# A decoder layer on eight cores: plain float32 products in place of high and low parts, one running scan, other orders

## The chip, the cores and the metric

The kernel runs on the 8 cores of one Trainium2 chip. Two cores share one batch row: each core computes the whole sequence's keys and values and half of the queries, and no core talks to another. The metric is the device time of the slowest core, in microseconds (us); lower is better. The engines are TensorE (PE in the profile, with PEld for its weight loads), VectorE (DVE), ScalarE (ACT), GpSimd (POOL) and SyncE (SP), which here only issues the DMAs.

## The reference

Everything is float32: x is (4, 1024, 256), the context (4, 77, 256). Three residual blocks follow each other:

```
x = x + attn(layernorm(x))     # Q, K, inv = linear maps; fwd = (Q V_b) * cumsum(K W_b)
                               # inv = cumsum(invK V_b) * (invQ W_b); tri = (Q V_t) * cumsum(K W_t) * (z X_t)
                               # ((fwd + a inv) U_b + a tri U_t + counts * bias) / counts @ WO
x = x + xattn(layernorm(x))    # causal softmax attention over 1024 + 77 context rows,
                               # out = (1 - alpha) * hidden + alpha * h_tilde, alpha = sigmoid(hidden gate_w + gate_b)
x = x + ffn(layernorm(x))      # fp4(x) @ fp4(w_gate), fp4(w_up); silu * up; fp4(h) @ fp4(w_down)
```

`fp4` divides each block of 16 numbers by a sixth of its largest magnitude, rounds to the FP4 grid and multiplies back. Weights and activations both go through it, so the float32 products must be exact enough not to move a number over a rounding edge.

## The kernel before

Tokens lie in eight tiles of 128 rows (`TILES`), in four pairs: tile 2s+1 of a pair is the core's own, tile 2s the other core's. The features (256) are two blocks of 128 (`KD`). The program is written out by hand for each engine: every engine executes its list of named steps from top to bottom, and semaphores tie the lists together. Nothing reorders them.

The stages: (1) layer norm 1, tiles turned by TensorE (`turn_xn`), folded projection weights (`make_inner`, `make_proj_w`); (2) `project(h, t)`: four products of up to 128 rows and 512 columns for each half h of the tokens; `scan` (cumulative sums with a reset at every tile, line 1354), `pair_sums_of`, `carry_on`, `offsets_of` (lines 1364, 1373, 1380, 1381) which join the tiles' sums, `bilinear`/`others` (line 1388) and `trilinear` (line 1403) on VectorE, `add_ranks` (line 414) on GpSimd; (3) `make_y` (line 1031 the mixing, line 1033 the bias times the token count, one row deep), x1, norm 2; (4) `gate`, `queries`, `logits`, softmax, `turn_prob`, `values`; (5) the mixture of attention and hidden state (`mix_slot` on VectorE, `gate_mixed`, `x2_slot` and `add_hid` on GpSimd, lines 435, 440, 430); (6) FP4 of x, `gate_up`, silu, FP4 of h, `turn_h`, `down` for four slots s, the output of each stored by one DMA.

Beside these runs the FP4 rounding of 12 pieces of the weights (`w_maxima` to `w_rescaled`): GpSimd scales, adds and subtracts a rounding number, and for pieces 0 to 4 also rescales (line 461); VectorE rescales pieces 5 to 11 (line 1534). VectorE turns each piece (line 1547).

The projections, the gate, the queries, the logits and `gate_up` are taken as three fp32r products (lines 934, 935, 936): ScalarE copies an operand to fp32r (its high part, line 609), VectorE subtracts that from the whole (its low part, line 1272), and TensorE adds high x high, low x high and high x low. The other products (`make_y`, `values`, `down`, the small weights) are plain float32; each of these shows as two matmul records in the trace, transposes as one.

Of the kernel before, what the change touches and what calls it, by code (L numbers as in the profile page):

```python
# [23 lines left out]
P = 128  # L24
# [44 lines left out]
GATE_UP_PIECES = 8  # L69
POOL_PIECES = 5  # L70
# [8 lines left out]
def decoder_layer(nc):  # L79
# [23 lines left out]
    with ExitStack() as ctx:  # L103
# [31 lines left out]
        woT = room(KD * D).rearrange("p (k n) -> p k n", k=KD)
        ub = room(KD * 2 * R).rearrange("p (k n) -> p k n", k=KD)
        att_in = room(4 * KD * D).rearrange("p (w k n) -> p w k n", w=4, k=KD)
        qw, kw, kwT, gwT = (att_in[:, w] for w in range(4))
        ctxT = room(KD * C).rearrange("p (k n) -> p k n", k=KD)
        kctx = room(KD * C).rearrange("p (k n) -> p k n", k=KD)  # L140
        assert at[0] <= 8 * I
        ffn_rows = early[:, 0:8 * I].rearrange("p (a u n) -> p a u n", a=4, u=2)
        sg, hh, hy, ht = (ffn_rows[:, a] for a in range(4))

# [4 lines left out]
        early_parts = [sb(n, [P, KD * (7 * R + 2 * D)], F32R) for n in ("early_high", "early_low")]  # L149
        proj_h, proj_l = (by_k(t[:, 0:KD * 7 * R]) for t in early_parts)  # L150
        att_h, att_l = (by_k(t[:, KD * 7 * R:KD * (7 * R + D)]) for t in early_parts)
        gwT_h, gwT_l = (by_k(t[:, KD * (7 * R + D):KD * (7 * R + 2 * D)]) for t in early_parts)
        xqT_h, xqT_l = (t[:, 0:PAIRS * KD * P].rearrange("p (s k n) -> p s k n", s=PAIRS, k=KD) for t in early_parts)
        att = sb("att", [P, KD, D])
        ctx_keys = sb("ctx_keys", [P, KD, CW])
        ctx_keys_h, ctx_keys_l = (sb(n, [P, KD, CW], F32R) for n in ("ctx_keys_h", "ctx_keys_l"))
        out_w = sb("out_w", [P, D])
        bias_row = sb("bias_row", [1, D])
        bias_cols = sb("bias_cols", [P, 2 * KD])
# [6 lines left out]
        shift1 = sb("shift1", [P, PAIRS])  # L166

        nrm = sb("nrm", [P, TILES, D])
        nT = [sb(n, [P, KD * S], F32R) for n in ("nT_high_parts", "nT_low_parts")]
        nT_h, nT_l = (by_k(t[:, :]) for t in nT)  # L170

        by_rank = sb("by_rank", [P, 10 * HTOK])
        sums = by_rank[:, 0:4 * HTOK].rearrange("p (h w n) -> p h w n", h=2, w=2)
        fwd = by_rank[:, 4 * HTOK:6 * HTOK].rearrange("p (h n) -> p h n", h=2)
        invz = by_rank[:, 6 * HTOK:8 * HTOK].rearrange("p (h n) -> p h n", h=2)
        ranks = by_rank[:, 8 * HTOK:10 * HTOK]
        hq = by_rank[:, 0:2 * IW].rearrange("p (u n) -> p u n", u=2)
        xh, xy, xu = (by_rank[:, (4 * HTOK + 2 * i * D):(4 * HTOK + 2 * (i + 1) * D)].rearrange("p (u n) -> p u n", u=2) for i in range(3))
        rounders = by_rank[:, 8 * HTOK:10 * HTOK].bitcast(BF16)
        h_rounder = rounders[:, 0:2 * I].rearrange("p (u n) -> p u n", u=2)  # L180
        x_rounder = rounders[:, 2 * I:2 * I + 2 * D].rearrange("p (u n) -> p u n", u=2)
        pair_sums = sb("pair_sums", [P, 2, 2, 2])
        carry = sb("carry", [P, 2, PAIRS + 1])
        offsets = sb("offsets", [P, 2, 2, HALF])
        powers_in, powers, shift2 = (sb(n, [P, 2, TILES]) for n in ("powers_in", "powers", "shift2"))
        gate_scale = sb("gate_scale", [P, 2, PAIRS])
# [3 lines left out]
        q_h, q_l = (sb(n, [P, KD, PAIRS * P], F32R) for n in ("q_h", "q_l"))  # L190
# [4 lines left out]
        inv_row, count_row = prob[0:1, 0, 0:S], prob[0:1, 1, 0:S]  # L195
# [74 lines left out]
        def own(s):  # L270
            return 2 * s + 1
# [1667 lines left out]
```

## Time and profile before

| | |
|---|---|
| median of 3 runs | 144.41 us (144.31 to 145.12) |
| span of the profiled core | 143.0 us (spans of the eight cores 137.7 to 143.0) |
| engines busy | PE 119.2, DVE 115.5, POOL 92.8, ACT 67.7 us |
| last matmul begun / ended | 137.60 / 140.43 us |

The profile gives its execution by the cores' spans only, so the time that goes with it is taken as the median, 144.41, which is 1.4 us more than the slowest span. All starts below count from the span's start on core 4, the slowest. A busy PE is pipelined: the pace of its matmuls is read from start to start, not from a record's own length.

### The profile page before, as it was taken

How to read it: one execution, taken by the hardware profiler on the slowest of the kernel's cores; microseconds unless marked ns; L12 is line 12 of the kernel's file. 1: busy time of each engine (PE TensorE's matmuls, PEld its weight loads, DVE VectorE, ACT ScalarE, POOL GpSimd, SP SyncE). 2: the span in 40 equal slices, each digit the busy share in tenths (PEclk: the TensorE clock that was granted, in tenths of full speed). 3: DMA queues.
4: the chain of work that ended last, by engine and by line, in shares of the span. 5: the costliest groups of instructions: out<-in, count | busy, mean ns of one | idle time of the engine just before them, and what ended most of it. 6: DMA issues, size and time to landing. Idle time of an engine off the chain costs nothing.

```text
span 143.0 us, 1924 instructions; the slowest of 8 cores (137.7 to 143.0 us)
## 1 busy us (share of the span) xinstructions
PE 119.2 (83%) x514; PEld 89.1 (62%) x514; DVE 115.5 (81%) x326; ACT 67.7 (47%) x159; POOL 92.8 (65%) x125
## 2 busy tenths in 40 slices
PE   4339899998599999899899986792899996499892
PEld 1039675574244864699699864680688674388771
DVE  0274999999999947478999999998939999978811
ACT  3024664521320053337798785374454757228420
POOL 5060349577645386279969968996975999485620
PEclk9999999999855577558999999999559999879999
DMA  3699995000000000000000000000000000001111
GB/s 94 156 360 330 319 308 190 0 0 0 5 0 2 0 2 0 0 2 5 0 0 0 0 0 0 0 5 0 2 0 0 0 0 0 0 0 44 37 37 37
DMA packets 3366, 6.91 MB, mean 48 GB/s; under 512 B 461, under 2 KB 1946, under 8 KB 3228
## 3 DMA queue, kind: packets, MB, share of 16 engines
q1 hardware_dynamic: 3356, 6.80, 15.1%
q8 instruction: 4, 0.07, 0.2%
q14 instruction: 6, 0.05, 0.1%
HBM read 6.27 MB, written 0.52 MB: 48 GB/s over the span
## 4 chain that ended last, share of the span: by engine, by line
DVE 38%; PE 36%; issue 9%; DMA 5%; POOL 4%; ACT 4%; SPq 1%; POOLq 0%; DVEq 0%; ACTq 0%
DMA early<-rank_weights 5%; PE ps L1174 5%; PE ps L1033 5%; PE ps L1031 5%; PE ps L934 4%; PE ps L936 3%; PE ps L935 3%; DVE by_rank L1403 3%; DVE w_scales L1519 3%; PE ps L1001 3%; DVE nT_low_parts L1272 2%; DVE w_turned L1547 2%; PE ps L959 2%; DVE gate_up_low L1272 2%; DVE nbias L1464 2%
## 5 line engine op out<-in xcount | busy, mean ns | idle before, releaser
L1174 PE MATMUL ps<-wd,hqT 128*128 128x256 f32 x48 | 13.0, 428 | 2.9 <-issue 2.3
L445 POOL TENSOR_TENSOR raw<-raw,w_scales 128x352 f32<-128x352 f32 (+1 forms) x12 | 9.9, 835 | 8.4 <-DVE w_scales L1528 6.8
L1174 PEld LDWEIGHTS ps<-wd,hqT 128*128 128x128 f32 x48 | 10.0, 214 | 5.4 <-issue 2.8
L934 PE MATMUL ps<-gate_up_high,early_high 128*128 128x512 f32 (+1 forms) x24 | 10.9, 454 | 2.5 <-DVE early_low L1272 2.5
L450 POOL TENSOR_TENSOR raw<-raw,w_rounder 128x352 f32<-128x352 f32 (+1 forms) x12 | 11.3, 952 | 1.2 <-ACT w_rounder L609 1.2
L455 POOL TENSOR_TENSOR raw<-raw,w_rounder 128x352 f32<-128x352 f32 (+1 forms) x12 | 12.0, 1006 | 0.1
L488 POOL TENSOR_TENSOR early<-early,by_rank 128x256 f32<-128x256 f32 (+2 forms) x8 | 7.7, 974 | 5.2 <-ACT by_rank L609 5.2
L736 ACT ACTIVATE w_rounder<-raw 128x352 bf16<-128x352 f32 (+1 forms) x12 | 6.0, 499 | 10.3 <-POOL raw L455 5.6
L420 POOL TENSOR_TENSOR powers<-powers_in,minus_half 128x2 f32<-128x2 f32 x8 | 5.4, 694 | 8.0 <-DVE powers_in L1427 8.0
L935 PE MATMUL ps<-gate_up_low,early_high 128*128 128x512 f32 (+1 forms) x24 | 10.0, 417 | 0.0
L936 PE MATMUL ps<-gate_up_high,early_low 128*128 128x512 f32 (+1 forms) x24 | 10.0, 416 | 0.0
L1277 DVE BATCH_NORM_STATS2 st<-X 128x6 f32<-128x256 f32 x8 | 2.9, 418 | 8.6 <-DMA X<-x_tiles 8.5
L1031 PE MATMUL ps<-out_w,by_rank 128*128 128x256 f32 x16 | 7.9, 589 | 2.2 <-DVE by_rank L1403 2.2
L934 PE MATMUL ps<-nT_high_parts,early_high 128*128 128x512 f32 (+2 forms) x24 | 9.3, 388 | 0.1
L1124 PE MATMUL ps<-V,probT 128*128 128x256 f32 x40 | 9.3, 379 | 0.0
L936 PE MATMUL ps<-nT_high_parts,early_low 128*128 128x512 f32 (+2 forms) x24 | 9.0, 377 | 0.0
L935 PE MATMUL ps<-nT_low_parts,early_high 128*128 128x512 f32 (+2 forms) x24 | 9.0, 377 | 0.0
L391 POOL TENSOR_TENSOR rstd<-var_eps,minus_half 128x2 f32<-128x2 f32 x4 | 2.7, 703 | 9.2 <-DVE var_eps L1288 9.2
L1124 PEld LDWEIGHTS ps<-V,probT 128*128 128x128 f32 x40 | 7.6, 189 | 1.1
L1033 PE MATMUL ps<-bias_row,prob 1*128 1x256 f32 x16 | 7.9, 584 | 0.0
L959 PE MATMUL ps<-ident,nrm 128*128 128x128 f32 x32 | 6.9, 370 | 1.0 <-ACT nrm L667 1.0
L934 PEld LDWEIGHTS ps<-gate_up_high,early_high 128*128 128x128 f32 x24 | 5.2, 216 | 3.8 <-DVE early_low L1272 3.1
(172 smaller groups left out, 380.6 us busy)
## 6 DMA issues: line engine op xcount, KB each, us to landing
raw<-ffn_weights SPq DMA_DIRECT2D x2, 704.0 KB, 11.8
early<-attention_weights SPq DMA_DIRECT2D x1, 1024.0 KB, 10.3
raw<-ffn_weights SPq DMA_DIRECT2D x1, 768.0 KB, 14.7
X<-x_tiles SPq DMA_DIRECT2D x2, 256.0 KB, 5.8
early<-wk_wq SPq DMA_DIRECT2D x1, 512.0 KB, 6.0
X<-x_tiles SPq DMA_DIRECT2D x1, 512.0 KB, 8.4
y_tiles<-X SPq DMA_DIRECT2D x4, 128.0 KB, 1.8
early<-winv SPq DMA_DIRECT2D x1, 256.0 KB, 5.9
```

Source lines behind the costliest of these rows:

```text
L445: g.tensor_tensor(blocks(r), blocks(r), wide(piece_scales(3, q)), ALU.mult).then_inc(w_scaled, 1)
L450: g.tensor_tensor(r, r, m, ALU.add).then_inc(w_added, 1)
L455: g.tensor_tensor(r, r, m, ALU.subtract).then_inc(w_rounded, 1)
L488: g.tensor_tensor(h_part(ht, s, c), h_part(hy, s, c), h_part(h_rounder, s, c), ALU.add).then_inc(h_added, 1)
L934: mm(o, wh, mh, start=start, stop=False, **kw)
L935: mm(o, wh, ml, start=False, stop=False, **kw)
L936: return mm(o, wl, mh, start=False, stop=stop, **kw)
L959: last = turn(ps[:, bank, (k * 2 + t) * P:(k * 2 + t + 1) * P], nrm[:, 2 * p + t, k * P:(k + 1) * P], ident[:])
L1031: mm(o, ranks[:, t * P:(t + 1) * P], out_w[:], start=True, stop=False)
L1033: mm(o, count_row[:, t * P:(t + 1) * P], bias_row[:], start=False, stop=True).then_inc(y_made, 1)
L1124: last = mm(ps[:, PV_BANK, 0:D], probT[:, s % 2, m, :], V[:, m - 1, :], start=False, stop=(m == 2 * s + 2))
L1174: last = mm(ps[:, DOWN_BANK, 0:D], hqT[:, s % 2, k * P:(k + 1) * P], wd[:, k * D:(k + 1) * D], start=(k == 0), stop=(k == KI - 1))
```

## The change

- The three fp32r products of the projections, gate, queries, logits and `gate_up` become one plain float32 product. The copies to high parts become plain copies on ScalarE; all low parts on VectorE (and one on GpSimd) are gone, and so are the copies `weights_high` of the turned weights.
- The scan of the second half starts from the first half's last sum; the resets, pair sums and carries are gone, and each offset is one small `tensor_scalar`. `products` writes into PSUM for the first factor; `add_ranks` moves from GpSimd to VectorE.
- The bias of y is an fp32r product of 128 rows, with counts and the bias in a high and a low row (`counts_copy`, `bias_low_row`), in place of a plain product one row deep.
- The two powers of a pair are one GpSimd instruction, four instead of eight. FP4 steps of the weights on VectorE and ScalarE take two pieces at once (`JOINTS`); all twelve pieces are rescaled by GpSimd.
- The mixture (`gate_mixed`, `x2_slot`) runs on VectorE in PSUM; `add_hidden` is one ScalarE activation. The scales of h lie in PSUM (`TABLE_BANK`). Slots take turns in two PSUM banks for `down`.
- Every engine's list is written in a new order. DMAs: the inverse counts load ahead of the second half of x, and a row of counts twice behind it, after a wait on a GpSimd memset.

```diff
             def project(h, t):
-                pe.wait_ge(xnT_low, 2 * h + 2)
-                pe.wait_ge(proj_w_l, KD)
+                pe.wait_ge(xnT_copied, 2 * h + 2)
+                pe.wait_ge(proj_copied, KD)
...
-                    last = mm_parts(ps[0:m, 4 * h + t, :], (proj_h[:, k, w], proj_l[:, k, w]),
-                                    (nT_h[:, k, c], nT_l[:, k, c]), start=(k == 0), stop=(k == KD - 1))
+                    last = mm(ps[0:m, 4 * h + t, :], proj[:, k, t * P:t * P + m], nT[:, k, half_cols(h)],
+                              start=(k == 0), stop=(k == KD - 1))
...
+            def spread_inverse_counts(h):
+                pe.wait_ge(in_inv_row, 16)
...
+                mm(ps[R:2 * R, 4 * h + F_BANK + 1, :], ones_row[:], inv_row[:, half_cols(h)], start=True, stop=True).then_inc(inv_spread, 1)
...
             def scan(h, w):
-                v.tensor_tensor_scan(sums[:, h, w, :], reset[:], ps[:, 4 * h + 2 * w, :], 0.0, ALU.mult, ALU.add).then_inc(scanned, 1)
+                v.tensor_tensor_scan(sums[:, w, 1 + h * HTOK:1 + (h + 1) * HTOK], ones_col[:].broadcast_to([P, HTOK]), ps[:, 4 * h + w, :],
+                                     start, ALU.mult, ALU.add).then_inc(scanned, 1)
...
             def trilinear(h):
-                v.tensor_tensor(ranks[R:2 * R, h * HTOK:(h + 1) * HTOK], fwd[R:2 * R, h, :], invz[R:2 * R, h, :],
+                v.tensor_tensor(ranks[R:2 * R, half_cols(h)], ps[R:2 * R, 4 * h + F_BANK, :], invz[R:2 * R, h, :],
                                 ALU.mult).then_inc(ranks_multiplied, 1)
+            def add_ranks(h):
+                v.tensor_tensor(ranks[0:R, half_cols(h)], ps[0:R, 4 * h + F_BANK, :], invz[0:R, h, :],
+                                ALU.add).then_inc(ranks_added, 1)
...
             def mix_slot(s):
-                v.scalar_tensor_tensor(hid[:, s, :], ps[:, PV_BANK, 0:D], rinv[:, s:s + 1], hid[:, s, :], ALU.mult, ALU.subtract).then_inc(mixed, 1)
+                v.scalar_tensor_tensor(pv(), pv(), rinv[:, s:s + 1], hid[:, s, :], ALU.mult, ALU.subtract).then_inc(mixed, 1)
+            def gate_mixed(s):
+                v.scalar_tensor_tensor(pv(), th[:, s, :], 1.0, pv(), ALU.add, ALU.mult).then_inc(gated, 1)
```

On VectorE, around the first half's products, stands before (nT_low_parts is a low part, w_scales the weights' FP4 scales, by_rank the sums, products and ranks):

```order
L1272 TENSOR_TENSOR nT_low_parts<-ps,nT_high_parts 128x2x256
L1373 TENSOR_TENSOR carry<-carry,pair_sums 128x1 x2
L1519 TENSOR_REDUCE w_scales<-raw 128x22
L1380 SCALAR_TENSOR_TENSOR offsets<-by_rank,cols,carry 128x2
L1381 SCALAR_TENSOR_TENSOR offsets<-by_rank,cols,carry 128x2
...
L1388 SCALAR_TENSOR_TENSOR by_rank<-by_rank,offsets,ps 128x128 x8
L1528 RECIPROCAL w_scales<-w_scales 128x22
L1403 TENSOR_TENSOR by_rank<-by_rank 64x512
L1354 SCALAR_TENSOR_TENSOR by_rank<-reset,ps 128x512 x2
```

and now (sums are the running sums, invz the second product, ranks the result of both halves):

```order
L1275 TENSOR_SCALAR offsets<-sums,cols 128x2 x2
L1417 RECIPROCAL w_scales<-w_scales 128x44
L1249 TENSOR_TENSOR bias_rows<-ps,bias_rows 32x256
L1287 SCALAR_TENSOR_TENSOR ps<-sums,offsets,ps 128x128 x4
L1407 TENSOR_REDUCE w_scales<-raw 128x44
L1287 SCALAR_TENSOR_TENSOR invz<-sums,offsets,ps 128x128 x4
L1293 TENSOR_TENSOR ranks<-ps,invz 64x512
L1417 RECIPROCAL w_scales<-w_scales 128x44
L1266 SCALAR_TENSOR_TENSOR sums<-ones_col,sums,ps 128x512
L1298 TENSOR_TENSOR ranks<-ps,invz 64x512
```

The low part and the carries are gone, the scan of the second half has moved in front of the last instruction that y waits for, and `add_ranks` is a VectorE instruction (line 1298).

On TensorE, after the projections, stands before (L1031 and L1033 are y, L1001 and L1018 small weights, L959 transposes):

```order
L1010 MATMUL ps<-early 128x77 x4
L1031 MATMUL ps<-out_w,by_rank 128x256
L1033 MATMUL ps<-bias_row,prob 128x256
L1001 MATMUL ps<-early 128x256 x4
L1018 MATMUL ps<-early 128x77 x4
L959 MATMUL ps<-ident,nrm 128x128 x8
```

and now (L921 is `project`, L975 and L976 are y, L942 `make_att`, L897 transposes):

```order
L921 MATMUL ps<-nT,proj 128x512 x2
L975 MATMUL ps<-out_w,ranks 128x256
L976 MATMUL ps<-bias_rows,counts 128x256
L921 MATMUL ps<-nT,proj 64x512 x2
L942 MATMUL ps<-att_in 128x256 x4
L952 MATMUL ps<-ctxT,att_in 128x77 x4
L897 MATMUL ps<-ident,nrm 128x128 x4
L960 MATMUL ps<-xu,att_in 128x77 x4
```

The first half's y stands between the second half's projections, `make_att` and `make_kctx` behind them, and the first transposes of norm 2 ahead of the second half's y.

## Rows read from the trace of the kernel before

**Rows 1.** The page: busy time of the engines, and the chain that ended last.
```profile
PE 119.2 (83%) x514; PEld 89.1 (62%) x514; DVE 115.5 (81%) x326; ACT 67.7 (47%) x159; POOL 92.8 (65%) x125
DVE 38%; PE 36%; issue 9%; DMA 5%; POOL 4%; ACT 4%; SPq 1%; POOLq 0%; DVEq 0%; ACTq 0%
```
**Rows 2.** Spans and mean granted clock of two cores.
```profile
core 1: 137.7 us, clock 0.938
core 4: 143.0 us, clock 0.881
```
**Rows 3.** TensorE by time: start, length, line, out<-in, count [idle before, releaser].
```profile
18.61 0.47 PE L934 MATMUL ps<-nT_high_parts,early_high 128*128 128x512 f32 x1
20.75 0.39 PE L934 MATMUL ps<-nT_high_parts,early_high 128*128 128x512 f32 x1
20.98 0.39 PE L935 MATMUL ps<-nT_low_parts,early_high 128*128 128x512 f32 x1
24.27 1.07 PE L980 MATMUL ps<-prob,ones_row 1*64 1x512 f32 x2
...
37.51 0.67 PE L1031 MATMUL ps<-out_w,by_rank 128*128 128x256 f32 x2 [2.25 <-DVE by_rank L1403]
42.42 1.22 PE L1033 MATMUL ps<-bias_row,prob 1*128 1x256 f32 x2
43.57 1.22 PE L1031 MATMUL ps<-out_w,by_rank 128*128 128x256 f32 x2
52.76 0.70 PE L1031 MATMUL ps<-out_w,by_rank 128*128 128x256 f32 x2
53.39 0.69 PE L1033 MATMUL ps<-bias_row,prob 1*128 1x256 f32 x2
57.38 1.97 PE L959 MATMUL ps<-ident,nrm 128*128 128x128 f32 x8
72.17 0.28 PE L935 MATMUL ps<-early_low,nT_high_parts 128*128 128x256 f32 x1
72.29 0.28 PE L936 MATMUL ps<-early_high,nT_low_parts 128*128 128x256 f32 x1
82.40 0.28 PE L1092 MATMUL ps<-mask,ident 128*128 128x256 bf16 x1
100.55 0.80 PE L934 MATMUL ps<-gate_up_high,early_high 128*128 128x512 f32 x1 [2.33 <-DVE early_low L1272]
107.35 0.34 PE L936 MATMUL ps<-gate_up_high,early_low 128*128 128x384 f32 x1
137.60 2.83 PE L1174 MATMUL ps<-wd,hqT 128*128 128x256 f32 x12
```
**Rows 4.** Granted clock: the page's 40 slices in tenths, then two stretches with each engine's busy time and PEclk.
```profile
PEclk9999999999855577558999999999559999879999
...
42.00:44.00 2.00, 2.00 (x5) 0.93 (x4) 2.00 (x10) 0.99 (x2) 0.03 (x1) 0.50 0.00 0
52.00:54.00 2.00, 2.00 (x7) 0.88 (x6) 0.45 (x2) 1.03 (x3) 1.96 (x3) 0.98 0.00 0
```
**Rows 5.** VectorE groups by form: busy, mean ns, idle before.
```profile
L1403 DVE TENSOR_TENSOR by_rank<-by_rank 64x512 f32<-64x512 f32 x2 | 6.4, 3176 | 0.1
L1272 DVE TENSOR_TENSOR nT_low_parts<-ps,nT_high_parts 128x512 fp32r<-128x512 f32 x8 | 5.4, 678 | 2.3 <-ACT nT_high_parts L609 2.3
L1272 DVE TENSOR_TENSOR gate_up_low<-w_turned,gate_up_high 128x352 fp32r<-128x352 f32 x8 | 5.4, 682 | 0.0
L1534 DVE TENSOR_TENSOR raw<-raw,w_scales 128x384 f32<-128x384 f32 x4 | 4.2, 1054 | 0.0
L1475 DVE SCALAR_TENSOR_TENSOR hid<-ps,rinv,hid 128x256 f32<-128x256 f32 x4 | 1.8, 452 | 0.0
L1272 DVE TENSOR_TENSOR early_low<-att,early_high 128x512 fp32r<-128x512 f32 x1 | 0.7, 678 | 0.0
```
**Rows 6.** GpSimd: the groups whose number changes.
```profile
L461 POOL TENSOR_TENSOR raw<-raw,w_scales 128x352 f32<-128x352 f32 x5 | 4.3, 873 | 0.0
L435 POOL TENSOR_TENSOR hid<-hid,th 128x256 f32<-128x256 f32 x4 | 3.6, 890 | 1.2 <-DVE hid L1475 1.2
L455 POOL TENSOR_TENSOR raw<-raw,w_rounder 128x384 f32<-128x384 f32 x4 | 4.4, 1121 | 0.1
```

More of the change, by code:

```diff
@@ L168, in decoder_layer @@
         nrm = sb("nrm", [P, TILES, D])
[L169 to L186, printed above, removed]
+        nT = sb("nT", [P, KD, S])
+        sums = sb("sums", [P, 2, S + 1])
+        offsets = sb("offsets", [P, 2, PAIRS, 2])
+        invz = sb("invz", [P, 2, HTOK])
+        ranks = sb("ranks", [P, S])
+        powers_in, powers, shift2 = (sb(n, [P, PAIRS, 2, 2]) for n in ("powers_in", "powers", "shift2"))
+        gate_scale = sb("gate_scale", [P, PAIRS])
+        one_more = sb("one_more", [P, PAIRS])
         V = sb("V", [P, TILES, D])
@@ L1383, in products @@
-            def products(h, w, out, done):
-                ve.wait_ge(projected, 4 * h + 2 * w + 2)
-                ve.wait_ge(offsets_made, (2 * h + w) * 2 + 2)
-                for i in range(HALF):
-                    c = slice(i * P, (i + 1) * P)
-                    last = v.scalar_tensor_tensor(out[:, h, c], sums[:, h, w, c], offsets[:, h, w, i:i + 1], ps[:, 4 * h + 2 * w + 1, c],
-                                                  ALU.add, ALU.mult)
-                last.then_inc(done, 1)
@@ new lines, in offsets_of, with products @@
+            def offsets_of(h, w):
+                ve.wait_ge(scanned, 2 * h + w + 1)
+                ve.wait_ge(in_cols, 16)
+                for s in range(2 * h, 2 * h + 2):
+                    ends = sums[:, w, 2 * s * P:2 * (s + 1) * P + 1]
+                    v.tensor_scalar(offsets[:, w, s, :], ends[:, 0::2 * P], ends[:, P:P + 1], col(COL_OWN_EARLIER), ALU.subtract,
+                                    ALU.mult).then_inc(offsets_made, 1)
+            def products(h, w):
+                ve.wait_ge(projected, 4 * h + 3 + w)
+                ve.wait_ge(offsets_made, 4 * h + 2 * w + 2)
+                if w == 1:
+                    ve.wait_ge(inv_spread, h + 1)
+                factor = ps[:, 4 * h + F_BANK + w, :]
+                for i in range(HALF):
+                    t, c = h * HALF + i, slice(i * P, (i + 1) * P)
+                    out = invz[:, h, c] if w else factor[:, c]
+                    last = v.scalar_tensor_tensor(out, sums[:, w, 1 + t * P:1 + (t + 1) * P], offsets[:, w, t // 2, 1 - t % 2:2 - t % 2],
+                                                  factor[:, c], ALU.add, ALU.mult)
+                last.then_inc(products_made, 1)
```

1407 lines of the change are left out of this document (621 added, 786 removed).

## Prediction

> **What bounds the kernel now.** I read the page first. TensorE and VectorE are both busy for four fifths of the span, and the chain that ended last is divided between them, 36% and 38% [rows 1]. Neither is the bound alone: the chain changes sides, so it has to be followed by time. The cores' spans come next: core 4 takes 143.0 us at a mean granted clock of 0.881, core 1 takes 137.7 at 0.938 [rows 2], so some 5 us of the metric are TensorE's clock. Then TensorE by time [rows 3], for its pace and for what it waited on:
>
> - fp32r, 512 columns: 20.75 to 20.98, 0.23 us. Three of them are 0.69. At 256 columns 0.12 (72.17 to 72.29), three 0.36.
> - Plain float32, 256 columns, is two records: 12 records of `down` in 2.83 us, 0.236 each, 0.47 a product.
> - y: a mixing product takes 0.63 (52.76 to 53.39) at the clock of 2.4 GHz, and 1.15 (42.42 to 43.57) at 1.2 GHz, where the granted clock is 0.50 [rows 4]. Its one-row bias product costs as much.
>
> TensorE waits twice for VectorE: 2.25 us until 37.51 for the product of line 1403, and 2.33 until 100.55 for a low part. Line 1403 is telling: 64x512 elements take 3.18 us on the mean [rows 5], against 0.68 for 128x512 elements of line 1272 that come from PSUM. GpSimd works on SBUF beside it.
>
> **TensorE pays for the change.** One plain product replaces three fp32r ones. For 512 columns no row shows a plain product of full depth. The two nearest bound it: twice the 256-column product less what fp32r saves by length (0.47 x 0.23/0.12 = 0.90), and the one-row product of line 980, 2 records in 1.07. I take 0.90, since its weights are as deep; both ends lie above 0.69. There are 16 projections of 512 columns, 16 products of 256 in gate and queries, and logits and `gate_up` come to 10 and 22 times 512 columns: 48 x 0.21 + 16 x 0.11 = 11.8 us more, at the high end 48 x 0.38 + 1.8 = 20. This is the part that a count of instructions (three become one) hides. The bias of y gives some back: a tile of y falls from 1.26 to 0.47 + 0.12 = 0.59, eight tiles 5.4 us at full clock, more on core 4, which made half of them at 0.50. TensorE is some 6 us busier than before at equal clock.
>
> **VectorE gains much more.** Gone are the low parts, 5.4 + 5.4 us for sixteen [rows 5] and an estimated 5 for the smaller ones; seven rescaled pieces (4 x 1.05, the three smaller ones 1.9 more by their size); the excess of line 1403 (6.4 against four instructions of an estimated 0.6 with `add_ranks`, so 4.0); carries, pair sums and long offsets, an estimated 4. Added are eight mixture instructions like line 1475, 8 x 0.45 = 3.6. That is 26 us less of 115.5. VectorE stops being a bound, and what comes in its place is TensorE in the second half.
>
> The move of the first factor to PSUM is where I expect line 1403's excess to go. A row for a 64x512 product with one side in PSUM is missing; 0.68 for 128x512 bounds it above, and the excess could stay only if GpSimd were not its cause (3.2 us each then, kept for the range). The Trainium skill (SBUF — State Buffer, Who interferes with whom) says that a VectorE instruction with two SBUF inputs and a GpSimd instruction that reads SBUF exclude each other for their whole length, and one with a single SBUF input does not. The 3.18 against 0.68 agrees with that.
>
> The scales of h now lie in PSUM, so 8 `h_scaled`, 8 `rescaled_h` and 16 small ones read or write it. The rows price that at nothing: line 1272 takes 678 ns with an input from PSUM and 678 without [rows 5]. The Trainium skill (VectorE: DVE Perf Modes, The TRN2 errata) gives PSUM sources 62 cycles more than SBUF ones, an estimated 2 us over the 32; the equal rows speak against it and the sum goes without.
>
> **GpSimd.** Seven more rescales at 0.87 (6.1) against four of lines 435, 440 and 430 each (3.6 for the first, an estimated 10 for all), four powers and two `add_ranks`. It is lighter, but the rescales of pieces 5 to 7 now stand ahead of `gate_up(0, 0)` on it, and those of 8 to 11 ahead of x of slot 1.
>
> **The path, by checkpoints on core 4.** I followed the four new lists in order at the prices above.
> 1. `project(0, 0)` starts at 18.61 before. The projection weights no longer wait for low parts, but `spread_inverse_counts` (1.0 us, and its DMA) is moved ahead of the first transposes and `counts_copy` (1024 columns) sits on ScalarE between the two projection copies. I put the start at 18.4: no gain.
> 2. First ranks: VectorE ends line 1403 at 37.4 before. Now scan, offsets, scan, offsets wait on projections that end at 20.2, 22.6, 27.0 and 28.8; two sets of products, two short `trilinear`/`add_ranks` and the next scan end at 33.0. y starts at 33.4 instead of 37.5, 4.1 earlier.
> 3. y of all tiles ends at 57.4 before. Now VectorE ends the second half's ranks at 45.2, and y of pair 3 ends at 49.3: 8.1 earlier. The rest of that gain is y's lower price and its rise to full pace.
> 4. Logits of slot 3 end at 82.6 before, now at 74.3: 22.9 us of TensorE work from 49.3 and an estimated 2.1 of waits. 8.3 earlier; the missing low parts between transposes, queries and logits are paid out again in plain products.
> 5. `gate_up(0, 2)` ends at 107.7 before. TensorE waited for low parts and the FP4 chain of x, and then ran at 1.2 GHz. Now 17.1 us of work follow 74.3 (17 transposes of P at 0.12, 21 products of V at 0.47, 4.9 for `gate_up`), end 91.7: 16.0 earlier. This is the largest single step.
> 6. The last `down` ends at 140.4 before. Behind 91.7 stand three `gate_up` slots of 4.9 (3.8 before), 24 transposes of h and 6 of x (3.6), and 24 products of `down` at 0.47 (11.3): 29.7, and an estimated 3.5 of waiting for the last slot's FP4 chain. That ends at 124.9, 15.5 earlier.
>
> From the last matmul to the end of the span 2.6 us remain as before (137.60 + 2.83 to 143.0): a span of 127.5. I add 2.5 for the clock: the lists leave TensorE idle for about 3 us before the first transposes of norm 2, like the 2.25 us before 37.51, after which the clock fell to 0.50 [rows 3, 4]; at 1.2 GHz the five us of work behind it cost up to 5 more, and half of that lies beside VectorE. That is 130.0, and with the 1.4 us that the median lies above the span 131.4.
>
> **Rivals.**
> - **GpSimd becomes the bound.** It must end 24 steps on pieces 6 to 11 and the FP4 steps of x before `gate_up` of slot 1. For it: I have it busy almost without a gap from 44 to 87 us, and line 455 costs 1.12 where I count about 0.95 on the mean [rows 6]; 35 instructions by 0.2 are 7 us, 138. Against it: `gate_mixed`, `x2_slot` and `add_hid` are gone from there, and VectorE's two-input instructions that would lock it are fewer.
> - **TensorE holds the lower clock (the slower side).** From 49 us on TensorE is the path, so each us of its work at 1.2 GHz now costs a whole one. Before, core 4 shows seven slices of 3.6 us at 0.5 and partial ones beside them [rows 4], an estimated 33 us; as much again on the path would be 16 us of work done twice as slowly, 129 + 16 = 145. It decides at about 15 us. For it: y, all plain float32, ran at 0.50 for some 14 us from 38 with TensorE busy all the while [rows 4]. Against it: values and `down`, plain too, ran at full pace, and the one-row products that y alternated with are gone.
> - **All cores keep the higher clock and the waits vanish.** Core 1 shows that 0.938 is possible. Then the 2.5 and part of the 5.6 us of estimated waits drop: 126.5.
> - **The relief of VectorE is not passed on,** since the new lists wait elsewhere (a copy on ScalarE between two products, `gate` behind `hidden`): this lies between the forecast and 138 and is counted with the first rival.
>
> **Numbers.** The forecast (128.5 to 134.5) gets 0.50, GpSimd or list waits (134.5 to 142) 0.25, the better case (below 128.5) 0.15, the slower clock 0.10. Of the last 0.07 is slower by over 0.5%, which is about what a measurement of this kernel can tell from no change, and 0.02 within it; the second case adds 0.01 within. Faster is 0.90. The range holds eight in ten: 126.0 to 139.5. Its upper end takes in the high price of plain products (8 us more) in part, since that would be on the path only from 49 us on.
>
> **What would show it.** Line 1403's successor at 0.6 to 0.7 us, y from about 33.5, pairs of records of plain 512-column products 0.85 to 0.95 us apart from pair to pair, the first `gate_up` at 80 to 84 us, TensorE with hardly a wait from 60 us to the end, VectorE busy for less than 95 us. It would be wrong if plain products cost 1.07, if a long stretch at 0.50 lay after 60 us, or if TensorE waited for a turned weight piece before the first `gate_up`.

## The result, and the profile after

The changed kernel takes 131.05 us (median of 5 runs, 129.48 to 131.45) beside 144.41 us for the kernel before: a ratio of 0.9001, 95% interval 0.8938 to 0.9064. The ratio is taken from the runs in which no half of the chip ran at a lower clock than the other, and so is a little better than the quotient of the two medians; on that footing the kernel after stands at 0.9001 x 144.4 = 130.0 us. Below, runs are compared by their ratio to the kernel before, times 144.4; where only two medians are given, there is no such ratio. The prediction was 131.4 us, with a range of 126.0 to 139.5.

The page of the kernel after, on its slowest core, which answers to [rows 1] and the first line of [rows 4]: busy time, granted clock in 40 slices, and the chain that ended last.

```profile
PE 110.0 (86%) x430; PEld 71.4 (56%) x430; DVE 91.8 (72%) x258; ACT 61.4 (48%) x131; POOL 78.2 (61%) x119
PEclk9975569999999999999869999999999999999999
PE 43%; DVE 19%; POOL 11%; issue 10%; ACT 7%; DMA 5%; SPq 1%; DVEq 0%; POOLq 0%
```

VectorE lost 23.7 us of work and half of its share of the chain; GpSimd, which owned 4% of the chain, now owns 11%. TensorE's busy time on these two slowest cores fell by 9 us, though its products became dearer: on core 1, less slowed in both kernels, it fell from 112.7 to 110.6. Spans and mean granted clock, beside [rows 2]:

```profile
core 2: 127.7 us, clock 0.946
core 4: 125.8 us, clock 0.986
```

Core 4, where the checkpoints were laid, now runs almost everything at 2.4 GHz (0.986, before 0.881); its granted clock in 40 slices, beside [rows 4]:

```profile
PEclk9999999999999995899999999999999999999999
```

TensorE by time on core 4, beside [rows 3]: start, length, line, operands, records, and the wait ahead.

```profile
19.22 1.96 PE L921 MATMUL ps<-nT,proj 128*128 128x512 f32 x4 [0.70 <-ACT proj L594]
35.51 0.67 PE L975 MATMUL ps<-out_w,ranks 128*128 128x256 f32 x2 [1.32 <-DVE ranks L1298]
46.81 0.66 PE L897 MATMUL ps<-ident,nrm 128*128 128x128 f32 x4 [2.51 <-ACT nrm L597]
47.44 0.94 PE L975 MATMUL ps<-out_w,ranks 128*128 128x256 f32 x2
51.70 0.59 PE L975 MATMUL ps<-out_w,ranks 128*128 128x256 f32 x2
51.94 0.47 PE L976 MATMUL ps<-bias_rows,counts 128*128 128x256 f32 x1
62.36 1.13 PE L1006 MATMUL ps<-att_in,nT 128*128 128x256 f32 x4 [2.63 <-ACT nT L594]
72.94 3.64 PE L1035 MATMUL ps<-nT,q_sb 128*128 128x512 f32 x8
76.42 0.27 PE L1038 MATMUL ps<-mask,ident 128*128 128x256 bf16 x1
84.47 3.60 PE L1094 MATMUL ps<-wgu,xqT 128*128 128x512 f32 x8
91.79 1.45 PE L1094 MATMUL ps<-wgu,xqT 128*128 128x384 f32 x4
93.94 1.98 PE L1094 MATMUL ps<-wgu,xqT 128*128 128x512 f32 x4 [0.48 <-ACT xqT L594]
104.23 0.44 PE L1082 MATMUL ps<-ident,xu 128*128 128x128 f32 x2 [0.35 <-POOL xu L479]
119.64 3.62 PE L1122 MATMUL ps<-wd,hqT 128*128 128x256 f32 x16
```

y starts at 35.5, its last tile ends at 52.4, the last logits at 76.6, `gate_up` of slot 0 at 93.1, the last `down` at 123.3. Four plain products of 512 columns (L1035) take 76.42 - 72.94 = 3.48 us, 0.87 each. Behind 63 us TensorE waits for 1.0 us in all (0.48, 0.35 and 0.18).

VectorE on the same core: the group that answers to line 1403 in [rows 5], then a stretch by time.

```profile
L1293 DVE TENSOR_TENSOR ranks<-ps,invz 64x512 f32<-64x512 f32 x2 | 1.4, 694 | 0.1
...
22.34 0.28 DVE L1412 TENSOR_SCALAR w_scales<-w_scales,consts 128x44 f32<-128x44 f32 x1
...
30.54 0.91 DVE L1412 TENSOR_SCALAR w_scales<-w_scales,consts 128x44 f32<-128x44 f32 x1
31.36 0.82 DVE L1413 TENSOR_SCALAR w_scales<-w_scales,consts 128x44 f32<-128x44 f32 x1
32.22 0.69 DVE L1293 TENSOR_TENSOR ranks<-ps,invz 64x512 f32<-64x512 f32 x1
```

The trilinear product fell from 3.18 us to 0.69. But a weight scale of 44 columns, 0.28 us where GpSimd is idle, takes 0.91 and 0.82 just ahead of it, where GpSimd works without a pause.

### The profile page after: what moved, and what is told of

The parts are those of the page before. It is cut to its first block, busy times and chain, and to the rows that moved or that the text cites. A ratio compares the mean times of both kernels' runs of the same rounds, so it can differ in the third digit from the quotient of the medians.

```text
span 127.7 us, 1655 instructions; the slowest of 8 cores (124.7 to 127.7 us)
## 1 busy us (share of the span) xinstructions
PE 110.0 (86%) x430; PEld 71.4 (56%) x430; DVE 91.8 (72%) x258; ACT 61.4 (48%) x131; POOL 78.2 (61%) x119
## 4 chain that ended last, share of the span: by engine, by line
PE 43%; DVE 19%; POOL 11%; issue 10%; ACT 7%; DMA 5%; SPq 1%; DVEq 0%; POOLq 0%
PE ps L1035 6%; PE ps L1122 5%; DMA rkq<-rank_weights 5%; PE ps L921 4%; PE ps L1070 4%; PE ps L890 4%; PE ps L1094 3%; POOL powers L435 3%; PE ps L897 2%; PE ps L1057 2%; PE ps L993 2%; POOL V L441 2%; DVE sums L1266 2%; PE ps L881 2%; POOL raw L458 2%
## 5 line engine op out<-in xcount | busy, mean ns | idle before, releaser
L1094 PE MATMUL ps<-wgu,xqT 128*128 128x512 f32 (+1 forms) x48 | 20.3, 561 | 0.7 <-ACT xqT L594 0.7
L445 POOL TENSOR_TENSOR raw<-raw,w_scales 128x352 f32<-128x352 f32 (+1 forms) x12 | 9.4, 803 | 10.5 <-DVE w_scales L1417 10.5
L921 PE MATMUL ps<-nT,proj 128*128 128x512 f32 (+1 forms) x32 | 15.2, 604 | 0.7 <-ACT proj L594 0.7
L1094 PEld LDWEIGHTS ps<-wgu,xqT 128*128 128x128 f32 x48 | 8.6, 190 | 8.3 <-issue 5.7
L485 POOL TENSOR_TENSOR ht<-hy,h_rounder 128x256 f32<-128x256 f32 (+2 forms) x8 | 6.7, 852 | 7.4 <-ACT h_rounder L594 7.2
L458 POOL TENSOR_TENSOR raw<-raw,w_scales 128x352 f32<-128x352 f32 (+1 forms) x12 | 9.6, 813 | 0.2
L921 PEld LDWEIGHTS ps<-nT,proj 128*128 128x128 f32 (+1 forms) x32 | 5.0, 176 | 8.1 <-issue 7.4
L1035 PE MATMUL ps<-nT,q_sb 128*128 128x512 f32 (+2 forms) x24 | 9.4, 529 | 0.0
L698 ACT ACTIVATE w_rounder<-raw 128x704 bf16<-128x704 f32 (+1 forms) x6 | 4.8, 802 | 9.4 <-POOL raw L445 9.4
L897 PE MATMUL ps<-ident,nrm 128*128 128x128 f32 x32 | 5.8, 318 | 3.1 <-ACT nrm L597 3.0
L897 PEld LDWEIGHTS ps<-ident,nrm 128*128 128x128 f32 x32 | 4.2, 162 | 6.5 <-ACT nrm L597 4.0
L1006 PE MATMUL ps<-att_in,nT 128*128 128x256 f32 x16 | 4.9, 432 | 2.6 <-ACT nT L594 2.6
L490 POOL TENSOR_TENSOR ht<-ht,h_rounder 128x256 f32<-128x256 f32 (+2 forms) x8 | 6.7, 852 | 0.4
```

The lines of the kernel that those rows point to most:

```text
L445: g.tensor_tensor(blocks(piece(q)), blocks(piece(q)), wide(piece_scales(3, q)), ALU.mult).then_inc(w_scaled, 1)
L458: g.tensor_tensor(blocks(piece(q)), blocks(piece(q)), wide(piece_scales(1, q)), ALU.mult).then_inc(w_quant, 1)
L485: g.tensor_tensor(h_part(ht, s, c), h_part(hy, s, c), h_part(h_rounder, s, c), ALU.add).then_inc(h_added, 1)
L897: last = turn(ps[:, bank, (k * 2 + t) * P:(k * 2 + t + 1) * P], nrm[:, 2 * p + t, k * P:(k + 1) * P], ident[:])
L921: last = mm(ps[0:m, 4 * h + t, :], proj[:, k, t * P:t * P + m], nT[:, k, half_cols(h)], start=(k == 0), stop=(k == KD - 1))
L1035: last = mm(flat[:, lo:hi], q_sb[:, k, q], nT[:, k, t], start=(k == 0), stop=(k == KD - 1 and not masked), skip_group_check=masked)
```

## The experiments

Line numbers of an experiment are up to eight off those of the kernel after.

**One part alone: plain products in the old lists.** Theory: VectorE's relief is the gain, and the low parts are most of it. Rival: plain products only cost, and the gain sits in the lists.

```diff
-                mm(o, wh, mh, start=start, stop=False, **kw)
-                mm(o, wh, ml, start=False, stop=False, **kw)
-                return mm(o, wl, mh, start=False, stop=stop, **kw)
+                return mm(o, wh, mh, start=start, stop=stop, **kw)
...
-            nrm_turned_low(0)
...
-            w_low_of(0)
```

> The kernel before with one part of the change alone: every float32 product in high and low parts is one plain product, the low parts are not made, and all lists keep their order. VectorE loses some 16 us (5.4 + 5.4 + about 5), TensorE gains about 11.8 us of product time. Theory (the gain is VectorE's relief, and the low parts are most of it): VectorE near 99 us busy, time 137 to 141, a third to a half of the 13.4 us. Rival (the gain sits in the other parts and in the new lists; plain products only cost): 143 to 147, with TensorE waiting at the same places as before.

Measured: 136.44 us, ratio 0.9503 (0.9443 to 0.9563), 137.2 us on the common footing. Busy times on its slowest core:

```profile
PE 115.8 (86%) x438; PEld 71.5 (53%) x438; DVE 104.2 (78%) x294; ACT 67.0 (50%) x159; POOL 90.0 (67%) x124
```

This part alone brings 7.2 of the 14.4 us. The rival is out: TensorE pays 0.87 us for what cost 0.69, and the kernel is still 5% faster. VectorE lost 11 us, not the 16 expected. Three things change here at once: VectorE has less to do, TensorE no longer waits for low parts, and the granted clock rises (0.936 to 0.987 by core, where it was 0.880 to 0.939). How the 7.2 us divide among them was not taken apart. The other half of the gain belongs to the remaining parts and the lists together; they were not taken apart further.

**The first factor back in SBUF.**

```diff
+        fwd = sg[:, :, 0:HTOK]
...
-                    out = invz[:, h, c] if w else factor[:, c]
+                    out = (invz if w else fwd)[:, h, c]
...
-                v.tensor_tensor(ranks[R:2 * R, half_cols(h)], ps[R:2 * R, 4 * h + F_BANK, :], invz[R:2 * R, h, :],
+                v.tensor_tensor(ranks[R:2 * R, half_cols(h)], fwd[R:2 * R, h, :], invz[R:2 * R, h, :],
```

> The kernel after, but the forward products are written to SBUF instead of PSUM (into the idle buffer of the SiLU), so that the trilinear product and the sum of the ranks (64x512, two each) read two SBUF inputs, as line 1403 did before. Theory (GpSimd at work on SBUF holds such an instruction up): they rise from 0.67 to 0.69 us to 2 to 3.2 us each, y starts 4 to 5 us later than 35.5 and the end moves by 5 to 8 us, 136 to 139 us. Rival (the 3.18 us of line 1403 had another cause): 0.7 us stays, time within 1 us of 131.

Measured: 131.78 us beside 144.57 for the kernel before. VectorE by time on core 4, the trilinear product (L1294) and the sum (L1299) of both halves:

```profile
32.98 1.22 DVE L1294 TENSOR_TENSOR ranks<-sg,invz 64x512 f32<-64x512 f32 x1
...
35.67 0.66 DVE L1299 TENSOR_TENSOR ranks<-sg,invz 64x512 f32<-64x512 f32 x1
...
47.15 0.69 DVE L1294 TENSOR_TENSOR ranks<-sg,invz 64x512 f32<-64x512 f32 x1
47.87 1.16 DVE L1299 TENSOR_TENSOR ranks<-sg,invz 64x512 f32<-64x512 f32 x1
```

Two of four are held up, for 0.5 us each, where 1.3 to 2.5 each were expected, and y starts 16.6 us after the first projection instead of 16.3. The time is 0.6 us above that of the kernel after by the medians (131.6 against 131.05 beside 144.4), and some 1.8 by the median core's span (125.8 in the kernel after), not 5 to 8. The theory fell in its size: two SBUF inputs alone don't make 3.18 us. What had been beside line 1403 before was a sum on GpSimd, released in the same moment. The kernel before on core 4, VectorE and then GpSimd:

```profile
33.28 4.08 DVE L1403 TENSOR_TENSOR by_rank<-by_rank 64x512 f32<-64x512 f32 x1
...
44.67 2.27 DVE L1403 TENSOR_TENSOR by_rank<-by_rank 64x512 f32<-64x512 f32 x1
...
33.20 1.25 POOL L414 TENSOR_TENSOR by_rank<-by_rank 64x512 f32<-64x512 f32 x1 [1.25 <-DVE by_rank L1388]
34.42 1.65 POOL L450 TENSOR_TENSOR raw<-raw,w_rounder 128x352 f32<-128x352 f32 x2
36.03 0.78 POOL L445 TENSOR_TENSOR raw<-raw,w_scales 128x352 f32<-128x352 f32 x1
36.78 1.30 POOL L455 TENSOR_TENSOR raw<-raw,w_rounder 128x352 f32<-128x352 f32 x1
```

The sum (line 414) began 0.08 us ahead of the product, and three more GpSimd instructions followed it without a gap before the product was done.

**The sum of the ranks back on GpSimd too.** The same kernel, with `add_ranks` on GpSimd and the trilinear product straight behind the products.

```diff
+            add_ranks(0)
             w_subtract(0)
...
             trilinear(0)
+            w_scales_of(2)
             w_inverses(2)
             scan(1, 0)
-            add_ranks(0)
```

> The kernel after with the forward products in SBUF (as in the run with the factor in SBUF) and the sum of the ranks on GpSimd, as before, where one and the same end of products releases it and the trilinear product on VectorE. Theory (the 4.08 us of the first instruction of line 1403 were a wait that lasted through several GpSimd instructions behind each other, and began with the sum issued in the same moment): the first trilinear product takes 2.3 to 4 us against 1.22 with the sum on VectorE, the time is 132 to 134.5. Rival (a wait lasts for one GpSimd instruction at most, and line 1403's length has a cause that neither step touches): 1.3 us or less, 131 to 132.

Measured: 136.77 us, ratio 0.9474 (0.9412 to 0.9536): 136.8 against 130.0. Core 3, VectorE, and then GpSimd in the same stretches:

```profile
30.62 0.69 DVE L1301 TENSOR_TENSOR ranks<-sg,invz 64x512 f32<-64x512 f32 x1
31.35 1.97 DVE L1415 TENSOR_SCALAR w_scales<-w_scales,consts 128x44 f32<-128x44 f32 x1
...
48.09 4.47 DVE L1301 TENSOR_TENSOR ranks<-sg,invz 64x512 f32<-64x512 f32 x1
...
30.67 1.78 POOL L436 TENSOR_TENSOR ranks<-sg,invz 64x512 f32<-64x512 f32 x1 [0.83 <-DVE invz L1295]
...
47.90 1.26 POOL L436 TENSOR_TENSOR ranks<-sg,invz 64x512 f32<-64x512 f32 x1 [0.42 <-DVE invz L1295]
49.13 1.52 POOL L464 TENSOR_TENSOR raw<-raw,w_scales 128x352 f32<-128x352 f32 x2
50.62 1.39 POOL L447 TENSOR_TENSOR V<-nrm,rows_sb 128x256 f32<-128x256 f32 x2
51.98 1.29 POOL L459 TENSOR_TENSOR raw<-raw,w_rounder 128x352 f32<-128x352 f32 x1
```

Read the two halves against each other. At 30.62 VectorE began 0.05 us ahead of GpSimd: its product took 0.69, and GpSimd's sum 1.78 instead of 1.26. At 47.90 GpSimd began first: VectorE's product lasted until 52.56, through five GpSimd instructions that stood behind each other without a gap, and GpSimd's next one was stretched (1.29, elsewhere 0.85). So most of the 3.18 us of line 1403 (4.08 and 2.27) is a wait that can go on through several GpSimd instructions. With the sum away from GpSimd all but 0.5 us of it goes, and the factor in PSUM takes the 0.5 too. Two things stay open. Whether the factor in PSUM would have done it all with the sum left on GpSimd was not run. And in the run before this one GpSimd also stood without a gap, from 28.9 to 39.3 us, and yet the product at 32.98 waited through one instruction only; what decides between one and several is not shown.

The 6.8 us are the price of both edits together, the waits of VectorE and the longer list of GpSimd (busy 81.6 us on core 4, against 78.1). The expectation had the wrong half (the first product was not held up) and too low a time.

**TensorE more, TensorE less.** `gate_up` gets a third product in each chunk, or keeps only one of its two.

```diff
+                mm(ps[:, c, 0:2 * n].rearrange("p (t n) -> p t n", t=2), xqT[:, s, 0, :], gate_up_w[:, :, 0, lo:lo + n],
+                   start=True, stop=True)
                 for k in range(KD):
...
-                for k in range(KD):
+                for k in range(1):
```

> The kernel after with TensorE work added alone: each chunk of gate_up makes its first product twice, and the second making overwrites the first. 12 products more, 8 of 512 columns at 0.87 us and 4 of 384 at 0.65, 9.6 us, all behind 84 us. Theory (TensorE is the path from 60 us on): the last down ends 8.5 to 9.6 us later, about 140 us. Rival (GpSimd or VectorE sets the end and TensorE only follows): less than 4 us, 131 to 135.

Measured: 139.46 us, ratio 0.9652 (0.9557 to 0.9748): 139.4, so 9.4 us more for 9.6 us of work (the two ratios leave 0.9 and 1.4 us open). TensorE's last `down` on core 4:

```profile
126.95 3.62 PE L1124 MATMUL ps<-wd,hqT 128*128 128x256 f32 x16
```

It starts 7.3 us later than in the kernel after (119.64). By core the shift lies between 5.8 and 11.8 us, where 8.5 to 9.6 were expected.

> The kernel after without the second of the two products of each gate_up chunk (half of the inputs of the layer are left out of the sum): 12 products less, 9.6 us of TensorE, all behind 84 us. Theory (adding 9.6 cost about as much, but behind TensorE stand chains that are nearly as long: x of slots 1 to 3 through GpSimd, h of slots 2 and 3): TensorE begins to wait in gate_up and for h, and only 3 to 6 us are gained, 125 to 128. Rival (TensorE is the bound by far): 121.5 to 123.

Measured: 130.76 us, ratio 0.906 (0.9008 to 0.9111): 130.8. With 9.6 us of TensorE's work gone, nothing is gained. TensorE on core 5:

```profile
93.09 1.13 PE L1094 MATMUL ps<-wgu,xqT 128*128 128x512 f32 x2 [1.51 <-ACT xqT L594]
...
103.71 0.44 PE L1082 MATMUL ps<-ident,xu 128*128 128x128 f32 x2 [2.66 <-POOL xu L479]
...
106.56 3.84 PE L1122 MATMUL ps<-wd,hqT 128*128 128x256 f32 x12
...
118.47 0.44 PE L1109 MATMUL ps<-ident,hq 128*128 128x128 f32 x2 [1.04 <-DVE hq L1460]
119.97 3.62 PE L1122 MATMUL ps<-wd,hqT 128*128 128x256 f32 x16
```

x of slot 3 comes at 103.7, where it came at 104.2 in the kernel after, though TensorE had 7.2 us less to do in the three slots ahead of it: it did not follow TensorE. Behind it another 2.4 us of work are gone, and they are lost again in the wait of 1.04 us and in the clock (12 records of `down` take 3.84 us, not 2.75). Core 5 from 104 us on, in this run and then in the kernel after; the number behind the five engines is the granted clock:

```profile
104.00:126.30 22.30, 18.21 (x80) 12.97 (x78) 12.94 (x40) 9.70 (x26) 10.34 (x14) 0.91 0.07 24
```

```profile
104.00:126.30 22.30, 18.66 (x86) 13.58 (x86) 13.26 (x40) 9.99 (x27) 10.36 (x14) 0.99 0.07 24
```

The two runs together say what neither says alone: TensorE is on the path, and up to x of slot 3 a second chain, the FP4 steps of x and h through VectorE, ScalarE and GpSimd, is just as long. Behind that the run does not tell the second chain from the clock, which fell with the waits and is worth an estimated 1.8 us there (22.3 x 0.08). The expectation of 3 to 6 us gained missed both.

**Rescales back on VectorE.** A look at that chain from its other side.

```diff
-            w_rescaled(6)
-            w_rescaled(7)
...
+                v.tensor_tensor(blocks(joint(j)), blocks(joint(j)), wide(joint_scales(1, j)), ALU.mult).then_inc(w_quant, 2)
...
+            w_rescaled_joint(3)
             w_turned_of(3)
```

> The kernel after with the six rescales of pieces 6 to 11 given back to VectorE as three instructions of 704 and 768 columns (some 1.8 to 2.1 us each by the 1.05 of line 1534 for 384), as before: GpSimd 5 us less, VectorE 6 us more. Theory (GpSimd is not the bound; VectorE has room behind 65 us): within 1 us of 131, rather slower. Rival (GpSimd's list sets the time of x and of gate_up): 128 to 129.5.

Measured: 134.36 us beside 144.26 by the medians, and 131.84 in the profiled run (clock 0.974 to 0.987). Its cores take 127.8 to 130.1 us, where those of the kernel after take 124.7 to 127.7. On core 4 GpSimd has 3.7 us less to do (74.4 against 78.1) and VectorE 3.4 more, and it costs 2 to 3 us: 131.84 against 129.51 in the profiled runs, and 2.8 by the median core. The three rescales on VectorE (L1416) stand between the steps of x; core 4:

```profile
73.45 1.36 DVE L1416 TENSOR_TENSOR raw<-raw,w_scales 128x704 f32<-128x704 f32 x1
...
83.96 1.31 DVE L1416 TENSOR_TENSOR raw<-raw,w_scales 128x768 f32<-128x768 f32 x1
...
88.80 1.32 DVE L1416 TENSOR_TENSOR raw<-raw,w_scales 128x768 f32<-128x768 f32 x1
...
95.95 0.43 DVE L1365 BATCH_NORM_STATS2 st<-X 128x6 f32<-128x256 f32 x1
```

The statistics of slot 3 start at 95.95, where the kernel after has them at 93.51. VectorE is idle for a quarter of this stretch (23.8 of 33 us busy from 60 us on in the kernel after), and still of the 4.0 us that are put in front of steps of x 2.4 arrive at those statistics and 2 to 3 at the end. That GpSimd's work alone is the bound is ruled out.

**Which part of the second chain.** x of slot 3 ahead of h of slot 0 on GpSimd, once with one product of `gate_up` and once on the best order below.

```diff
+            x_add(3)
+            x_subtract(3)
+            x_rescaled(3)
             h_add(0, 0)
             h_subtract(0, 0)
-            x_add(3)
-            x_subtract(3)
-            x_rescaled(3)
...
             turn_x(3)
-            turn_h(0, 0)
             gate_up(3, 0)
+            turn_h(0, 0)
```

> The kernel with one product for each gate_up chunk (half of the inputs left out of the sum), and on GpSimd the three steps of x of slot 3 ahead of the two of h of slot 0 (1.52 us each), on TensorE gate_up(3, 0) ahead of the transposes of h of slot 0. With one product the end had not moved, and TensorE waited 2.66 us for x of slot 3. Theory (the second chain, level with TensorE, goes through GpSimd's h of slot 0 to x of slot 3 and to the last gate_up): the wait falls below 1 us, gate_up(3, 0) starts 2 us earlier, the time falls by 1 to 2.5 us to 128.3 to 129.8. Rival (the level chain is another one, through h of slots 1 and 2 on VectorE and ScalarE, which set when gate_up(3, 1) and (3, 2) are read): 130.3 to 131.3.

> The kernel with the maxima late (126.51 us) and the same two moves. Theory (TensorE and the other chain are level, TensorE's work is all there): within 0.7 us of 126.5. Rival (the second chain is the longer one): 124.5 to 125.5.

Measured: 132.27 us, ratio 0.915 (0.9092 to 0.9207), against 0.906 without the moves; and 128.41 us, ratio 0.8896 (0.8857 to 0.8936), against 0.877. Both are slower, outside what either theory said, the second one clearly; in the first one the two intervals overlap a little. TensorE of the first one, core 7:

```profile
101.86 0.44 PE L1082 MATMUL ps<-ident,xu 128*128 128x128 f32 x2 [0.61 <-POOL xu L479]
105.18 1.88 PE L1094 MATMUL ps<-wgu,xqT 128*128 128x512 f32 x2 [2.88 <-ACT xqT L594]
```

The wait for GpSimd's x went from 2.66 to 0.61 us and came back one instruction later as 2.88 us for the copy on ScalarE, whose list still had h ahead of it. So new orders on GpSimd and TensorE do not shorten this chain while ScalarE keeps its own. Which engine's list holds it in the end was not settled.

**TensorE's waits ahead of 63 us.** First the one of 2.63 us.

```diff
             gate(2)
+            logits(1)
             gate(3)
...
             values(0)
-            logits(1)
```

> The kernel after with one move on TensorE: logits(1), 2.2 us of work that is ready, stands ahead of gate(3), which waits 2.63 us for the last copy of nT. Theory (TensorE is the path): the 2.6 us of waiting fill, the clock does not fall behind them, and the end comes 1.2 to 2.6 us earlier, 128.5 to 130; the lower end of the gain if turn_x(0), which has only 1.2 us in hand on GpSimd's x, starts to wait. Rival (another engine is level with TensorE): no change, 131.

Measured: 127.48 us, ratio 0.8855 (0.8821 to 0.8889): 127.9, 2.1 us gained. The wait for nT is 0.4 us now, and another of 0.8 for the exponential shows behind it. The median core's span fell by only 1.0 (125.8 to 124.8), the slowest one's by 2.1 (127.7 to 125.6). The other half of the gain goes with the clock: no core has a slice below 0.9 of the clock behind 60 us any more, as cores 1 and 2 had.

Then the two places where VectorE sets y, on top of this order:

```diff
-            w_scales_of(2)
             trilinear(0)
-            w_inverses(2)
-            scan(1, 0)
             add_ranks(0)
+            w_scales_of(2)
+            w_inverses(2)
+            scan(1, 0)
```

> The kernel with logits(1) ahead of gate(3), and on VectorE the trilinear product and the sum of the ranks of the first half stand ahead of the two weight scales of line 1412 and 1413 (0.91 and 0.82 us), their inverses and the scan of the second half. Theory: y starts 2.2 us earlier than at 35.5, but VectorE works without a gap until 47 us, so that the second ranks, what follows them and the end stay: 127.5, within 0.5. Rival (the 2 us by which y came late are 2 us of the end): 125.5.

Measured: 128.5 us, ratio 0.8915 (0.8853 to 0.8977), no gain. On core 4 y starts 15.5 us after the first projection instead of 16.3 (14.8 to 15.9 by core), with no wait for VectorE left: now it stands right behind `project(1, 1)`. The last y ends 33.2 us after the first projection in both, on core 4. The rival is out, and the theory holds in its mechanism; its 2.2 us were 0.8, and the time lies 0.5 us above its band.

```diff
+            make_ctx_keys()
             turn_nrm(0)
             make_y(2)
-            make_ctx_keys()
             make_y(3)
```

> The kernel with logits(1) ahead of gate(3), and the context keys (1.0 us at 2.4 GHz, 1.8 where the clock had fallen) moved on TensorE into the wait of 2.5 us before the first transposes of norm 2, with the copy that they need on ScalarE ahead of normalise2. Theory (the waits of TensorE that are left before 60 us are on the path, and cost once more by the clock): y of all tiles ends 1.0 to 1.8 us earlier and the end 0.7 to 1.8, 125.7 to 126.8. Rival (VectorE, busy until 57 us, sets the pace there): 127.5.

Measured: 127.36 us, ratio 0.8835 (0.8776 to 0.8895), against 0.8855: y of all tiles ends 0.7 to 2.5 us earlier by core, counted from the first projection, but at the end the difference is below what these runs can tell.

Last, the maxima of three weight joints taken out of VectorE's full stretch (27 to 57 us), and the copy of nT and the exponential put ahead of two tanh:

```diff
             aggregate2(3)
-            w_maxima(3)
             variances2(1)
...
             hidden_scales(1)
-            w_maxima(4)
             x1_tile(4)
...
             nrm_turned_copy(2)
+            nrm_turned_copy(3)
+            exp_slot(0)
             gate(0)
```

> The kernel with logits(1) ahead of gate(3) and the context keys in the gap, and further: on VectorE the maxima of the weights of joints 3, 4 and 5 (0.85, 0.93, 0.95 us at 42.9, 49.4 and 55.5) stand behind the second norms, and the maximum of logits(0) ahead of gate(0); on ScalarE the last copy of nT and the exponential of slot 0 stand ahead of the two tanh. Theory (VectorE works without a gap from 27 to 57 us and is the path there; TensorE is it behind): y of all tiles 0.9 us earlier, x of the second half 1.8, the waits before turn_prob(0) go (0.9 + 0.4), the end comes 1.5 to 2.5 us earlier than 127.4: 125 to 126. Rival (GpSimd, whose first scale of joint 3 comes later, holds gate_up up): 127.4 or above.

Measured: 126.51 us, ratio 0.877 (0.8725 to 0.8814): 126.6. This is 0.9 us less than the run before it, where 1.5 to 2.5 were expected, and a difference that these runs hardly tell from none; against the run with logits(1) alone it is clear. It beats both kernels, by 12.3% and 2.6%, with every engine's busy time within 0.2 us of the kernel after on core 4. All eight cores are between 122.5 and 124.4 us; the slowest:

```profile
core 3: 124.4 us, clock 0.957
```

## Why the prediction was right, and where it was not

The time and the main reason held, as far as the runs take them apart: VectorE's relief, with the waits that go with it, is what the change passes on, TensorE pays for it, and the sum is a gain of a tenth. But that the forecast of 131.4 lies so close is in part luck: it came out of errors of both signs.

| checkpoint, core 4 | before | forecast | measured |
|---|---|---|---|
| 1: first projection starts | 18.61 | 18.4 | 19.2 |
| 2: y starts | 37.51 | 33.4 | 35.5 |
| 3: y of all tiles ends | 57.4 | 49.3 | 52.4 |
| 4: logits(3) end | 82.6 | 74.3 | 76.6 |
| 5: gate_up(0, 2) ends | 107.7 | 91.7 | 93.1 |
| 6: last down ends | 140.4 | 124.9 | 123.3 |

- **Step 1 missed by 0.8.** ScalarE's `counts_copy` takes 1.05 us between the two projection copies, and TensorE waits 0.70 for the second. It was named and then costed at nothing.
- **Step 2 missed by 1.3 beyond that.** The step does not name the two weight scales ahead of the trilinear product, which take 0.28 us each with GpSimd idle; beside GpSimd they took 0.91 and 0.82. The run with the ranks first shows that on core 4 0.8 us of what stands there delays y, and none of it the end.
- **Step 3 missed by 1.0 more.** The wait of 2.51 us was foreseen and left out of y's price: y of the second half began at 1.2 GHz on core 4 (0.94 us for the two records at 47.44, 0.59 at 51.70). The 2.5 us for the clock were added once, at the end. The slowest core lies 1.9 us above core 4, so the size was about right, but by luck: that core (2) kept its clock at this place and lost it behind 60 us.
- **Steps 4 and 5 came 0.8 and 0.9 us shorter** than forecast each.
- **Step 6 was 3.0 us too dear.** Waits took 1.0 us and not 3.5, a `down` product 0.43 and not 0.47 (the 2.83 us for 12 records [rows 3] hold the last record's own length), and a plain 512-column product 0.87 and not 0.90. With it put right alone, the forecast would have been 128.4, too low.
- **The clock was given no share of its own in steps 3 to 6.** The stretches between the checkpoints from y's start on had a granted clock of 0.61, 0.83, 0.86 and 0.95 on core 4 before, and have 0.90, 1.00, 1.00 and 1.00 now. Of the 8.6 us by which the stretch up to `gate_up(0, 2)` became shorter (25.1 to 16.5), up to 3.5 are the clock's (25.1 x 0.14). Fewer waits and the higher clock came together, and no run separates them.
- **The price of the products**, 11.8 us for TensorE, was 2 us too high: 48 x (0.87 - 0.69) + 16 x (0.43 - 0.36) = 9.8. A tile of y takes 0.57 (four from 35.51 to the next product at 37.78) for the 0.59 forecast, and eight give 8 x (1.26 - 0.57) = 5.5 us back.
- **VectorE's relief** was put at 26 us and is 23.7.
- **The price of line 1403** was right in its amount (0.69 us now), but the prediction let the factor's move to PSUM take the excess away. With the sum on VectorE that move is worth 0.5 us in two of four instructions. Moving the sum away from GpSimd is enough for the rest, and the prediction counted that move only as two more instructions on VectorE.
- **PSUM tables at no cost** held: `rescaled_h` takes 0.42 us for 256 columns. The purest comparison is the trilinear product, 694 ns with one input in PSUM, and 0.69 us with both in SBUF where it was not held up.
- **"TensorE is the path from 49 us on"** is half true. It has hardly a wait, as forecast, and 9.6 us more of its work cost 9.4. But 9.6 us less gained nothing, of which the lower clock behind the waits explains an estimated 1.8. A row of waits near zero says that an engine is on the path, and not that it is alone there. The prediction priced the FP4 chain as 3.5 us of waits for the last slot; up to x of slot 3 it ran level with TensorE.
- **The rivals:** GpSimd as the bound by itself is ruled out by the rescales, which cost 2 to 3 us when they went from it to VectorE. The lower clock on the path did not come: of the seven slices at 0.5 on core 4 [rows 4] one is left. A better case with all cores at the higher clock is real, but it needed another order: 126.5.

The Trainium skill (SBUF — State Buffer, Who interferes with whom) says more than the prediction drew on: a VectorE `tensor_scalar` can enter a mode that takes the ports shared with GpSimd, and whichever engine issues first gets them for its whole instruction. The 0.91 us against 0.28 of line 1412 agree with the first part, and the product of 0.69 us that began 0.05 us ahead of GpSimd's sum of 1.78 with the second; the 4.47 us went on over five GpSimd instructions, and there the measurement decides.

## What to carry to other kernels

Before crediting one edit with the end of a slow instruction, look at what ran on the other engine in the same microseconds: here the wait followed from which of two engines issued first, and it could go on through five instructions of the other one. And test a bound in both directions, with work added and with work taken away; only the second shows the chain that stands level. When the work of the engines is settled, look at the short waits: filling one of 2.6 us by moving one call gave 2.1 us, half of it with the clock. A wait that another engine's full list covers gave nothing that could be measured (the context keys).

## What was not expected of the hardware

- A VectorE `tensor_scalar` of 44 columns from SBUF (lines 1412 and 1413) takes 0.28 to 0.31 us with GpSimd idle, and mostly 0.8 to 0.9 and up to 1.97 us beside a busy GpSimd.
- A 64x512 product with two SBUF inputs waited through five GpSimd instructions on end, 4.47 us. When it issued 0.05 us earlier than GpSimd, it took 0.69, and GpSimd's sum grew from 1.26 to 1.78.
- The granted clock fell behind a wait of 2.5 us on seven of eight cores of the kernel after. Over 46 to 52 us it is 0.72 on core 4:

```profile
46.00:52.00 6.00, 5.19 (x24) 4.62 (x24) 5.92 (x17) 4.30 (x11) 5.03 (x7) 0.72 0.00 0
```

Core 2 kept 1.00 there, fell behind the next wait instead (0.95 over 60 to 93 us), and was the slowest of all. Core 1 fell in both places. From the first transposes of norm 2 to x of slot 3 core 4, with the first fall alone, takes 57.4 us, core 2, with the second alone, 58.4, and core 1, with both, 58.8. So the fall behind 60 us costs 1.4 of the 1.65 us that 0.95 over 33 us takes from TensorE, and the one at 46 us 0.4 of 1.7: it is mostly hidden beside VectorE. Filling the first wait in part did not keep the clock up: with the context keys moved, the two records of y's first product in the second half still took 1.18 us on core 5.
